# Five value units of one context chunk moved into the first token attention, the last turn of each head pair moved to ScalarE, and three token attentions cut into quarters

## The diff under test

Three things are changed together. (1) The five other value units of chunk 4 (`WHOLE`) are projected in L0a, in place of `warm` products, copied by ScalarE into free space, written to DRAM in one dump with the earlier twelve units, and read back in L2x; that dump now waits for all of them, ahead of the loads behind it in the same queue. The loop of L2x no longer projects them. (2) In L2x and L3x turn 6 is copied by ScalarE in place of VectorE, the two halves of the next scores come one and two turns later, and the turn of a quad of outputs comes behind turn 6. (3) L0a, L1a and L2a go by quarters of four heads; in L1a a root on ScalarE and five VectorE operations replace a power on GpSimd, a copy and a scaling fall away, and three units of chunk 1 move from L1a into L1f.

```diff
-KEPT = {"L2x": 2, "L3x": 0}
+WHOLE = 4
+KEPT = {"L2x": [0 if c == 1 else 7 if c == WHOLE else 2 for c in range(7)], "L3x": [0] * 7}
...
-    return "act" if u[0] == "T" and u[2] not in (0, 1, TURNS - 1) else "dve"
+    return "act" if u[0] == "T" and u[2] not in (0, 1) else "dve"
...
                     load_pack(layers[1])
-                    sp.wait_ge(s["held_taken"], len(HELD))
-                    sp.dma_start(held_out, held).then_inc(s["held_out"], 16)
+                    sp.wait_ge(s["held_taken"], len(PASSING))
+                    sp.wait_ge(s["after_taken"], len(AFTER))
+                    sp.dma_start(held_out[:, 0:IN_ARENA], held_a).then_inc(s["held_out"], 16)
+                    sp.dma_start(held_out[:, IN_ARENA:len(HELD)], held_b).then_inc(s["held_out"], 16)
...
+            def after(n, bank, free=0):
+                ...
+                b = AFTER[n][1]
+                chunk = sc[:, 0:2, :].rearrange("p h (k n) -> p h k n", k=KD)
+                for t in (2 * b, 2 * b + 1):
+                    part, at = divmod(t, TB // 2)
+                    for k in range(KD):
+                        last = mm(bank[:, (t % 2) * D:(t % 2 + 1) * D], chunk[:, part, k, at * P:(at + 1) * P],
+                                  early_wv[:, k, :], start=(k == 0), stop=(k == KD - 1))
+                last.then_inc(s["after_ready"], 1)
...
# norm, norm2 and qkv of L0a (TensorE)
-                    warm(T2[:, 0], 11)        # 13 in norm2, 25 in qkv
+                    after(0, S4[:, 2])
+                    warm(T2[:, 0], 3)
+                    after(1, S4[:, 3])
+                    warm(T2[:, 1], 5)
+                    after(2, T2[:, 1])
+                    after(3, O2[:, 1])
+                    after(4, S4[:, 3], 2)
+                    warm(S4[:, 2], 1)
...
# the loop of L2x and L3x (TensorE)
                 for m in range(PAIRS):
-                    turn(m, 0)
-                    turn(m, 1)
+                    for g in range(3):
+                        turn(m, g)
                     if m + 1 < PAIRS:
                         scores(m + 1, 0)
-                    turn(m, 2)
                     turn(m, 3)
                     project(m, 0)
                     turn(m, 4)
+                    turn(m, 5)
+                    if m + 1 < PAIRS:
+                        scores(m + 1, 1)
+                    turn(m, TURNS - 1)
                     if quad_turned(m) is not None:
                         turn_quad(quad_turned(m))
-                    if m + 1 < PAIRS:
-                        scores(m + 1, 1)
-                    for g in range(5, TURNS):
-                        turn(m, g)
                     project(m, 1)
                     multiply(m)
...
# the loop (ScalarE)
-                    take_turned(m, 4)
-                    take_turned(m, 5)
+                    for g in range(4, TURNS):
+                        take_turned(m, g)
                     if m + 1 < PAIRS:
                         soften(2 * m + 2)
                     project(m, 1)
...
# L0a, L2a (TensorE)
-                    need(pe, "dve", f"{layer}.AT")
-                    for h in range(H):
-                        last = mm(O2[:, 1, h * (DH + 1):(h + 1) * (DH + 1)], mats3[:, h, :], vaug[:, h, :],
-                                  start=True, stop=True)
+                    for b in range(4):
+                        need(pe, "dve", f"{layer}.AT{b}")
+                        for h in range(4 * b, 4 * b + 4):
+                            last = mm(O2[:, 1, h * (DH + 1):(h + 1) * (DH + 1)], mats3[:, h, :], vaug[:, h, :],
+                                      start=True, stop=True)
...
# L1a (VectorE)
-                    need(dve, "pool", f"{layer}.rstd2")
+                    need(dve, "act", f"{layer}.std2")
+                    link(V.reciprocal(head_b, head_b))
+                    ...
-                    need(dve, "pe", f"{layer}.S_ps")
-                    link(V.tensor_tensor(mats3, S4f.rearrange("p (h n) -> p h n", h=H),
-                                         bcast(C["causal_bias"], H, False), ALU.add))
-                    link(V.tensor_reduce(head_a[:, 0:H], mats3, X, ALU.max))
-                    done("dve", V.tensor_tensor(mats3, mats3, bcast(head_a[:, 0:H], P), ALU.subtract), f"{layer}.sm")
+                    for b in range(4):
+                        four, of = mats3[:, 4 * b:4 * b + 4], head_a[:, 4 * b:4 * b + 4]
+                        need(dve, "pe", f"{layer}.S{b}")
+                        link(V.tensor_tensor(four, S4[:, b].rearrange("p (h n) -> p h n", h=4),
+                                             bcast(C["causal_bias"], 4, False), ALU.add))
+                        link(V.tensor_reduce(of, four, X, ALU.max))
+                        done("dve", V.tensor_tensor(four, four, bcast(of, P), ALU.subtract), f"{layer}.sm{b}")
...
# L1a (ScalarE): exp of a quarter, and the copy of a turned quarter in place of VectorE's of all
+                    soft(0)
+                    for b in range(1, 4):
+                        soft(b)
+                        take_turned(b - 1)
+                    take_turned(3)
```

More of the change, by code:

```diff
@@ L84, in stage_lists @@
             add(layer, **NORM2)
[L85 to L86 removed]
+            add(layer, pe=["gate_ps", "qkv_ps", "qkT_ps", *[f"A{b}" for b in range(4)], "num_ps"],
+                dve=["g", "qk", "qblk", *[f"AT{b}" for b in range(4)]], act=["sig"])
             add(layer, **TAIL)
         elif layer == "L2a":
[L89 removed]
+            add(layer, pe=["qkv_ps", "qkT_ps", *[f"A{b}" for b in range(4)], "num_ps"],
+                dve=["neg", "qk", "qblk", *[f"AT{b}" for b in range(4)]], act=["elu"])
             add(layer, **TAIL)
         elif layer == "L1a":
[L92 to L93 removed]
+            add(layer, pe=["qkv_ps", "qkT_ps", *[f"{n}{b}" for n in ("S", "turned") for b in range(4)], "num_ps"],
+                dve=["var2", "qk", "kblk", *[f"sm{b}" for b in range(4)]],
+                act=["std2", "p0", "p1", "pT0", "p2", "pT1", "p3", "pT2", "pT3"])
             add(layer, **TAIL)
@@ L155, in __init__ @@
         for m in range(PAIRS):
-            units += [("T", m, g) for g in range(4)] + [self.projected(m, 0), ("T", m, 4)]
+            units += [("T", m, g) for g in range(4)] + [self.projected(m, 0)] + [("T", m, g) for g in range(4, TURNS)]
             if quad_turned(m) is not None:
                 units.append(("O", quad_turned(m)))
-            units += [("T", m, g) for g in range(5, TURNS)] + [self.projected(m, 1)]
+            units.append(self.projected(m, 1))
         units.append(("O", PAIRS // 2 - 1))
@@ L173, in projected @@
         u = self.table[j][i]
-        if u[0] == "V" and c + 1 == EARLY:
+        if u[0] == "V" and (c + 1 == EARLY or u[1] < self.kept[c + 1]):
             return None
@@ L180, in emptied @@
         return self.counts[emptied_by(u)][self.at[u] + 1]
-HELD = [(c, b) for c in range(NC) if c != EARLY for b in range(KEPT["L2x"])]
+HELD = [(c, b) for c in range(NC) for b in range(KEPT["L2x"][c])]
+PASSING = [(c, b) for c, b in HELD if b < 2]
+AFTER = [(c, b) for c, b in HELD if b >= 2]
 HELD_AT = 4480
-assert HELD_AT + len(HELD) * 2 * D <= NK
+IN_ARENA = (NK - HELD_AT) // (2 * D)
+assert KD * D + (len(HELD) - IN_ARENA) * 2 * D <= CH
 PLANS = {layer: Plan(layer) for layer in PROJECTED}
@@ L461, in _ @@
                                 sp.wait_ge(s[f"{part}_summed"], (c - 2) * (KD if half else 1))
-                                held_so_far = sum(1 for h in HELD if h[0] <= c - 3)
+                                held_so_far = sum(1 for h in PASSING if h[0] <= c - 3)
                                 if half == 0 and held_so_far:
@@ L519, in load_held @@
                     def load_held(c):
-                        n = HELD.index((c, 0))
-                        sp.wait_ge(L["L0x"]["held_out"], 16)
+                        n, units = HELD.index((c, 0)), plan.kept[c]
+                        sp.wait_ge(L["L0x"]["held_out"], 32)
                         if c >= 2:
                             sp.wait_ge(s["pv_done"], NP * (c - 1))
-                        sp.dma_start(vv[:, c % 2, 0:2 * KEPT[layer], :].rearrange("p (u t) d -> p u (t d)", t=2),
-                                     held_out[:, n:n + KEPT[layer]]).then_inc(s["held_in"], 16)
-                    if KEPT[layer]:
+                        sp.dma_start(vv[:, c % 2, 0:2 * units, :].rearrange("p (u t) d -> p u (t d)", t=2),
+                                     held_out[:, n:n + units]).then_inc(s["held_in"], 16)
+                    if plan.kept[0]:
                         load_held(0)
@@ L553, in _ @@
                             load_mask(c)
-                            if KEPT[layer] and c != EARLY:
+                            if plan.kept[c]:
                                 load_held(c)
@@ L668, in early @@
                 last.then_inc(s["early_ready"], 1)
+            def after(n, bank, free=0):
+                s = L["L0x"]
+                if n == 0:
```

(95 more changed lines are left out.)

76 lines of the change are left out of this document (41 added, 35 removed).

## The computation

```python
x = x + L0_xattn(ln(x), ctx); x = x + L0_attn(ln(x)); x = x + L0_ffn(ln(x))     # L0x mean of ctx; L0f 8 experts
x = x + L1_xattn(ln(x), ctx); x = x + L1_attn(ln(x)); x = x + L1_ffn(ln(x))
x = x + L2_xattn(ln(x), ctx, ctx, mask); x = x + L2_attn(ln(x)); x = x + L2_ffn(ln(x))
x = x + L3_xattn(ln(x), ctx, bias);      x = x + L3_attn(ln(x)); x = x + L3_ffn(ln(x))

def L2_xattn(Q, K, V, mask):        # 16 heads of 16; L3_xattn alike, with an added bias in place of the mask
    q, k, v = split(Q @ Wq.T + bq), split(K @ Wk.T + bk), split(V @ Wv.T + bv)
    s = where(mask == 0, -inf, q @ k.T / sqrt(16))
    return merge(softmax(s) @ v) @ Wo.T + bo
def L0_attn(x):                     # linear, causal, gated; L2_attn alike with elu + 1, without gate
    ...
def L1_attn(x):                     # 16 heads of 16, k and q normalised per head
    k, q, v = ln(heads(x @ Wk.T)), ln(heads(x @ Wq.T)), heads(x @ Wv.T)
    s = where(causal, -inf, q @ k.T / sqrt(16))
    return merge(softmax(s) @ v) @ Wu.T
```

## Where the time went without the edit

| | before |
|---|---|
| time, median of 3 (lowest to highest) | 1710.79 us (1709.24 to 1713.7) |
| the profiled execution: its time, its span | 1712.22 us, 1710.4 us |
| TensorE matmul / VectorE / ScalarE busy, share of the span | 92% / 63% / 50% |
| granted TensorE clock, mean | 0.981 |
| L0a, about | 43 to 75 us |
| L1a, about | 301 to 349 us |
| L2x loop of 56 pairs, about | 417 to 970 us |

### One profiled run, no edit

The page is one execution under the profiler, slowest core; times in us unless marked ns, Lnnn a source line. Parts: engine busy times, 40 slices in busy tenths (PEclk is TensorE's granted clock), DMA queues, the critical chain, the costliest instruction groups (busy, mean ns, idle before and its releaser), DMA issues.

```text
span 1710.4 us, 34666 instructions
## 1 busy us (share of the span) xinstructions
PE 1572.2 (92%) x14196; PEld 1167.7 (68%) x14196; DVE 1084.5 (63%) x2038; ACT 855.1 (50%) x1249; POOL 15.1 (1%) x23
## 2 busy tenths in 40 slices
PE   6998978998999999999987898899999999998897
PEld 5776467775667777677766666667777777776664
DVE  5422322546787878878787423777888787878631
ACT  3021032104777676767676121577666666667610
POOL 0000000100000000000000000000000000000000
PEclk9999999999999999999999899999999999999999
DMA  9666845236243335334230365434343242424344
GB/s 384 213 195 203 287 129 172 120 129 243 88 164 109 145 142 181 134 129 164 88 130 8 123 230 214 167 109 161 137 157 143 97 152 88 152 88 160 143 177 202
DMA packets 39308, 267.65 MB, mean 156 GB/s; under 512 B 4760, under 2 KB 5016, under 8 KB 30360
## 3 DMA queue, kind: packets, MB, share of 16 engines
q1 hardware_dynamic: 39160, 265.55, 43.1%
HBM read 159.49 MB, written 3.28 MB: 95 GB/s over the span
## 4 chain that ended last, share of the span: by engine, by line
PE 74%; DVE 10%; DMA 8%; issue 5%; ACT 3%; SPq 1%; POOL 1%; DVEq 0%; ACTq 0%
PE T L790 12%; PE O L812 11%; PE S L776 7%; PE T L748 7%; PE O L790 6%; PE T L761 5%; PE S L648 4%; PE O L748 3%; PE O L947 3%; PE S L1096 3%; PE T L643 2%; DVE sc L1605 2%; DMA ctx_in<-in_ctx_cols 2%; PE O L761 2%; DVE pT L1571 2%
## 5 line engine op out<-in xcount | busy, mean ns | idle before, releaser
L1605 DVE CUSTOM_DVE_ANT_0 sc<-S,mask_bias,small 128x896 f32<-128x896 f32 x336 | 380.0, 1144 | 12.2 <-PE S L776 9.5
L1209 ACT ACTIVATE sc<-sc,small 128x1792 f32<-128x1792 f32 x168 | 299.8, 1786 | 12.4 <-DVE small L1605 9.5
L1195 ACT ACTIVATE pT<-T 128x512 f32<-128x512 f32 x293 | 169.1, 595 | 149.2 <-PE T L790 148.8
L812 PE MATMUL O<-pT,arena 128*32 128x128 f32 x6272 | 198.7, 278 | 44.6 <-DVE pT L1571 44.6
L790 PE MATMUL T<-consts,sc 128*128 128x128 f32 x1552 | 231.7, 280 | 1.7 <-ACT sc L1209 0.8
L812 PEld LDWEIGHTS O<-pT,arena 128*32 128x32 f32 x6272 | 168.5, 111 | 84.6 <-issue 51.8
L790 PEld LDWEIGHTS T<-consts,sc 128*128 128x128 f32 x1552 | 170.7, 141 | 64.2 <-issue 31.2
L1571 DVE COPY pT<-T 128x512 f32<-128x512 f32 x225 | 151.3, 687 | 94.4 <-PE T L790 94.3
L776 PE MATMUL S<-keys,q 64*128 64x512 f32 (+1 forms) x896 | 151.1, 415 | 14.9 <-DVE small L1605 13.7
L1195 ACT ACTIVATE pT<-O 128x512 f32<-128x512 f32 x155 | 92.2, 595 | 88.6 <-PE O L790 88.1
L1605 DVE CUSTOM_DVE_ANT_0 packs<-S,mask_bias,small 128x896 f32<-128x896 f32 x112 | 128.3, 1145 | 0.0
(11 more groups left out here) (348 smaller groups left out, 1980.9 us busy)
## 6 DMA issues: line engine op xcount, KB each, us to landing
keys<-keys_hl SPq DMA_DIRECT2D x112, 896.0 KB, 7.9
ctx_in<-in_ctx_cols SPq DMA_DIRECT2D x46, 896.0 KB, 8.1
wide<-in_ctx_rows SPq DMA_DIRECT2D x14, 896.0 KB, 5.7
wide<-in_up_L0f SPq DMA_DIRECT2D x8, 1408.0 KB, 9.5
sc<-in_ctx_cols SPq DMA_DIRECT2D x10, 896.0 KB, 11.0
wide<-in_up_L2f SPq DMA_DIRECT2D x8, 1024.0 KB, 6.6
wide<-in_down_L2f SPq DMA_DIRECT2D x8, 1024.0 KB, 4.8
wide<-in_up_L3f SPq DMA_DIRECT2D x4, 2048.0 KB, 8.9
```

The source lines that it names most:

```text
L812: last = mm(O2[32 * g:32 * g + 32, 1, at:at + P], vv[:, c % 2, b, j * 32:(j + 1) * 32], pT2[:, t * P:(t + 1) * P], start=(b < 4), stop=(b ...
L1195: nc.scalar.activation(pT2[:, g * BANK:(g + 1) * BANK], ring(plan, u), ACT.Copy).then_inc(s["t_act"], 1)
L1209: nc.scalar.activation(weights_of(n), weights_of(n), ACT.Exp, bias=n_best[c % 2][:, h:h + 1], scale=-1.0, accum_out=l_new[c % 2][:, h:h + ...
L1605: V.tensor_tensor_reduce(weights_of(n)[:, i * HC:(i + 1) * HC], S4f[:, n % 2 * 2 * BANK:n % 2 * 2 * BANK + HC], mask_bias[:, i * HC:(i + 1 ...
```

## Measured

Change in run time: -1.5%.

The changed kernel took 1685.35 us, median of 4 runs (1683.28 to 1689.75), against 1712.24 us before (1709.24 to 1713.92, with one run more than in the table above): ratio 0.9848, 95% interval 0.9821 to 0.9876, or 26 us (21 to 31). The profiled execution took 1683.57 us, its span is 1681.6 us.

The account below looks back on a forecast made before the run. TensorE is busy 92% of the span, so a stretch pays only where TensorE idles or loses work. Terms 14 + 4 + 8 + 5 = 31 us faster gave 1680 us, range 1664 to 1696 us.

Parts of the forecast that it names:

- The second token attention: Second token attention: softmax in quarters 10 us, root for power 3, dropped copy and scale 1; gain 14 us.
- a ScalarE root and five small VectorE operations: Second token attention: these cost about 2 us in place of the 5.45 us GpSimd power; gain 3 us.
- the softmax: Second token attention, score products to end of last products: quarters cut 21.4 us to 11.4 us; gain 10 us.
- The last quarter: Second token attention: after 0.9 us and 7.5 us of VectorE pieces, the final quarter takes about 3 us.
- The first and the third token attention: Quarters hide most of one 2.30 us mask pass in the first and part of one in the third; gain 4 us.
- cost nothing: First token attention: the five new units replace warming products there, at no cost in time.
- still in time: First expert loads: the later dump delays them, but they were expected to arrive without making anything wait.
- The order of the cross loops: Cross attention loops: 22 pairs gain about 0.6 us, 24 lose 0.2; net gain 8 us.
- The feared cost: Cross loops: extra 0.60 us ScalarE copy paid in 111 pairs, 67 us, ending about 1755 us; chance of slower 0.03.
- The five units in the loop: Cross loop: 9.4 us of TensorE work leaves; pairs then wait for VectorE and exp, so gain 5 us.

## Review

### Why the prediction was right in size, and where its terms were off

The forecast was 31 us faster, the measurement 26 us (21 to 31). The main cause of the gain is the overlap of the quarters in the token attentions. With the third part of the change alone the kernel took 1694.97 us, 18 us (14 to 22) less than before. With the quarters kept, but each engine waiting again until the engine before it had done all four, the changed kernel took 1698.57 us, a gain of 17 us (ratio 0.9901) in place of 26; its second and third token attentions took 47.1 and 30.5 us, about as long as before the change (47.6 and 30.1). All three token attentions together were 18.3 us longer there, but the feed-forward part behind the first was 5.6 us shorter. The second cause is the order of the cross loops: done alone, 11 us (7 to 15). The five moved units, which the title names first, gave nothing in the end: without them the kernel took 1682.2 us. That the sum came so near is in part luck: one term was 5.6 us too high and a loss of 6.2 us was booked at nothing, but another term was 5.1 us too low.

**The second token attention, forecast 14 us, measured 8.4.** In four other executions with the overlap it gave 6.5 to 7.5 us (40.1 to 41.1 us long, against 47.6). That engines would overlap was right: with each step waiting for all four quarters the stage was 7.9 us longer again. Two steps were mis-sized. The forecast took a gain of 3 us for a ScalarE root and five small VectorE operations in place of the 5.45 us GpSimd power. The root itself takes 0.24 us, but it stands on ScalarE behind copies of early value units (the last one ahead of it starts at 314.39 us) and a table load of 1.28 us. So VectorE's large operations could go on 5.3 us after the variance was ready, where it had been 5.5 us. From the first projection to the turned queries and keys the stage went from 15.4 to 13.7 us only (304.64 to 320.01 before, 306.35 to 320.05 after), 1.7 us for root, copy and scaling together, against 4 forecast. The Trainium skill (ScalarE: Activation LUTs, "What ACT_TABLE_LOAD costs") gives about 1283 ns for such a load, and this trace agrees with 1.28 us.

The other step is the softmax, from the score products to the end of the last products: from 21.4 to 14.7 us, so 6.7 us in place of 10. The forecast's 0.9 us to the first scores, 7.5 us of VectorE pieces and 3 us of last quarter measured 1.2, 8.3 and 5.2 us. The last quarter is the term most off, and it ran at half clock: TensorE was busy 4.46 of 6 us up to 332 us, and then its granted clock was 0.51 for the last products, the output and beyond. In the timeline a quarter of the products took 1.06 us at clock 1.00 and 1.87 us at the end. The forecast priced the last quarter as if the clock would stay. In the five executions with the overlap the clock of this stage was 0.81 to 0.87, in the three without it 0.95 or 0.96. Whether the shorter waits or the work dropped from them brings the earlier fall was not separated, and what that clock costs was not measured by itself.

**The first and the third token attention, forecast 4 us, measured 9.1.** The first gave 3.2 us and the feed-forward part behind it lost 6.2. The step that failed is that the units "cost nothing", since the first expert loads, though delayed by the later dump of value units to DRAM, would be "still in time": the second expert waited 2.5 us for weights, and its products ran at a lower clock (0.50 from 88 to 92 us), 7.5 in place of about 5 us. With only the loads put ahead of the dump, that part took 83.0 us instead of 88.05 and the kernel 1682.14 us. The third gave 5.9 us, more than forecast, but by luck in part: the same code took 24.2 to 25.6 us in four executions, and 28.6 us in a fifth, at clock 0.80 instead of 0.93 to 0.98. Without the overlap it took 28.9 to 30.5 us. The Trainium skill (TensorE: Matmul & The Clock Gate, "What's actually happening") says that the point at which the clock changes varies from run to run, and these executions agree.

**The order of the cross loops, forecast 8 us.** By the loops' lengths 7.2 and 0.9 us when done alone. The forecast let some pairs gain about 0.6 us and others lose 0.2, and in the first loop that is what happened: from one pair's products to the next, 18 pairs were 0.2 to 0.6 us shorter, 8.7 us in all, and ten were 0.14 or 0.15 us longer. In the second loop only two pairs gained more than 0.15 us. With the scores ahead of the last turn, the products no longer wait for a VectorE copy queued behind a score pass, but in the changed kernel still wait 31.2 us for ScalarE's, against 44.6 before. The feared cost, one exposed ScalarE copy in each of 111 pairs, did not come; ScalarE was busy 392 of 506 us in the first loop, VectorE 382.

**The five units in the loop, forecast 5 us of 9.4 us of TensorE work.** TensorE's busy time in the loop fell by 9.2 us. The loop is 505.85 us long with the units moved and the new order, 510.86 with the order alone and 511.56 with only the units taken out again. Of this difference 3.9 us lie in the seven pairs that no longer project the units, the same in three executions with them; most of the rest is in each comparison one pair at a lower clock. So the term was somewhat high, and the forecast booked no cost for the units: the delayed loads took 5 us back.

**What stays open.** With the old order put back into the changed kernel, its loops were 10 us longer in the trace, yet the ratio was no different (0.9848 both). The intervals are 0.4 to 0.6% wide, the two were not timed on the same occasion, and that trace is of the slowest of four runs; the order done alone says 0.66%. By the traces the units gain 3.9 us in the loop and lose some 5 us or more in the feed-forward part (88.1 and 90.6 us in two executions with them, 81.7 to 83.3 where the loads were in time). By the ratios, 0.9848 with and 0.9802 without, they cost some 8 us, with two intervals that just touch. And with the loads ahead of the dump, where the traces promise some 4 us for the units, the median was that of the kernel without them. So whether the units are worth anything once the loads go first is not shown.

### What to carry to other kernels

Moving work into an idle stretch is free only if what follows in the same queue does not wait for it: look for the waits that the issuing queue passes through, and put urgent loads ahead of a dump that nobody needs soon. Where several engines work one after the other on banks that are already separate, let each bank release the next engine; here it was worth more (18 us done alone) than taking 9.2 us of TensorE work out of a loop that other engines also hold back (3.9 us). When waits become shorter and work in them is dropped, look at the granted clock of the stage behind them before you price its matmuls.

### What was not expected of the hardware

A `pow` on GpSimd over 128x32 elements took 5.45 us, while over 128x1 it took 0.55 to 0.67 us. A stage with the same code can differ by 4 us with its granted clock: the third token attention took 24.2 us at 0.98 and 28.6 us at 0.80. Two runs of one kernel differ as much: the changed kernel's four went from 1683.28 to 1689.75 us, with mean granted clocks from 0.984 to 0.975 in the same order of speed.
